# Two-block up products, and a block's products in pieces over more groups

### What does this kernel compute?

```python
# gnn(layernorm(x)), alpha = 0.5
hx = einsum('ni,rio->rno', x, weight)            # 8 relations
agg = segment_sum(hx[edge_type, src], dst, num_segments=6250)
x = x_in + agg * 0.5 ** 0.5 + h_bias + (x @ loop_weight) * 0.5 ** 0.5
# ffn(layernorm(x)), hidden width 1024, half of the nodes selected
w = x @ wr + br
sel_idx = top_k(w, 3125)[:3124]
y = (gelu(x[sel_idx] @ w1 + b1) @ w2 + b2) * w[sel_idx]
out = x_before_norm + zeros.at[sel_idx].set(y) + x
```

### What was edited?

Up products take two blocks at once (256 columns), in two halves that share the banks; relation products are split into four pieces of eight (with the loop products), down products into two pieces of four; the offsets in ticks grow to 20. The last block, 48, has no partner and is done alone among the radix rounds. The waits for `sum_taken` and `onehot_ready` go from TensorE to ScalarE's staging, and the waits for the weights go to their first use. `hidden` and `normed_t` are twice as wide; the radix rounds' `compared` lies in the one-hot buffer.

```diff
@@ -65,9 +65,10 @@
     KR = KC * R
     OPEN = P + W
     WAIT_CLEAR = 3
-    LOOP, LOOP_TAKE, CLOSE, CLEAR, RELATION, ENTER, DEVIATE, NORM = -1, 0, 1, 2, 2, 4, 5, 6
-    TURN, TURN_TAKE, UP, GELU, DOWN, LEAVE = 7, 8, 9, 10, 12, 13
-    TICKS = NG + LAG + LEAVE
+    LOOP, LOOP_TAKE, CLOSE, CLEAR, RELATION, ENTER, DEVIATE, NORM = 0, 1, 1, 2, 2, 6, 7, 8
+    TURN, TURN_TAKE = 9, 10
+    UP, GELU, DOWN, LEAVE = (12, 14), (13, 15), (16, 18), (18, 20)
+    TICKS = NG + LAG + LEAVE[1]
 
     def closing_group(b):
 
@@ -80,7 +81,8 @@
     closes = [closing_group(b) for b in range(NB)]
     closed_at = {g: b for b, g in enumerate(closes)}
     closing = {g + LAG: b for b, g in enumerate(closes)}
-    assert len(closing) == NB and NG % 2 == 0 and all(closes[b] + LEAVE < closes[b + 2] for b in range(NB - 2))
+    closing_two = {tick: b // 2 for tick, b in closing.items() if b % 2 == 1}
+    assert len(closing) == NB and NG % 2 == 0 and all(closes[b] + LEAVE[1] < closes[b + 2] + UP[0] for b in range(NB - 2))
     SELECTED = max(1, int(0.5 * N)) - 1
     SCALE = 0.7071067811865476
     EPS = 1e-5
...
@@ -512,6 +514,10 @@
 
             def stage_group(g):
 
+                if g >= 2:
+                    act.wait_ge(sum_taken, g - 1)
+                if g % 2 == 0:
+                    act.wait_ge(onehot_ready, min(g + LAG, NG - 1) // 2 + 1)
                 act.wait_ge(summed, g + 1)
                 nc.scalar.activation(stage[:, g % STAGES, :], banks[g % STAGES][:, 0:D], ACT.Copy).then_inc(staged, 1)
 
@@ -539,19 +545,20 @@
 
             def ffn_turn_take(b):
                 act.wait_ge(ffn_turned, b + 2)
-                act.wait_ge(ffn_up, b + 1)
-                nc.scalar.activation(normed_t[:, :, :].rearrange("p k n -> p (k n)"), banks[4][:, 0:D],
+                act.wait_ge(ffn_up, 2 * (b // 2) + 1)
+                nc.scalar.activation(normed_t[:, :, b % 2 * P:(b % 2 + 1) * P], banks[4][:, 0:D].rearrange("p (k n) -> p k n", k=KC),
                                      ACT.Copy).then_inc(ffn_norm_t, 1)
 
-            def ffn_activate(b, half):
+            def ffn_activate(u, half):
+                width = min(2, NB - 2 * u) * P
+                act.wait_ge(ffn_up, 2 * u + half + 2)
                 if half == 0:
-                    act.wait_ge(ffn_up, b + 2)
-                    act.wait_ge(ffn_down, b + 1)
-                for m in range(half * HC // 2, (half + 1) * HC // 2):
-                    last = nc.scalar.activation(hidden[:, m, :], banks[5 + m // 4][:, m % 4 * P:(m % 4 + 1) * P],
-                                                ACT.Gelu_apprx_tanh, bias=b1_col[:, m:m + 1])
-                if half == 1:
-                    last.then_inc(ffn_gelu, 1)
+                    act.wait_ge(ffn_down, 2 * u + 1)
+                for m in range(HC // 2):
+                    last = nc.scalar.activation(hidden[:, half * HC // 2 + m, 0:width],
+                                                banks[5 + m // 2][:, m % 2 * 2 * P:m % 2 * 2 * P + width],
+                                                ACT.Gelu_apprx_tanh, bias=b1_col[:, half * HC // 2 + m:half * HC // 2 + m + 1])
+                last.then_inc(ffn_gelu, 1)
 
             act.wait_ge(small_in, 16 * 5)
             act.wait_ge(tables_ready, 1)
@@ -571,8 +578,11 @@
                 if g - LOOP_TAKE in closing:
                     loop_take(closing[g - LOOP_TAKE])
                 for half in range(2):
-                    if g - GELU - half in closing:
-                        ffn_activate(closing[g - GELU - half], half)
+                    if (g - GELU[half]) in closing_two:
+                        ffn_activate(closing_two[g - GELU[half]], half)
+
+            for half in range(2):
+                ffn_activate(NB // 2, half)
 
         @block.tensor
         def _(pe):
...
@@ -645,8 +655,8 @@
             def sum_group(g):
 
                 slot = g % RING
-                if g % 2 == 0:
-                    pe.wait_ge(onehot_ready, g // 2 + 1)
+                if g == 0:
+                    pe.wait_ge(onehot_ready, 1)
                 pe.wait_ge(gathered[slot], 16 * J * (g // RING + 1))
                 for j in range(J):
                     last = nc.tensor.matmul(banks[g % STAGES][:, 0:D], onehot[0:EP, g % SLOTS, j, :],
@@ -655,8 +665,6 @@
 
             def turn_group(g):
 
-                if g >= 2:
-                    pe.wait_ge(sum_taken, g - 1)
                 pe.wait_ge(staged, g + 1)
                 for k in range(KC):
                     last = nc.tensor.transpose(banks[TURNS[g % 2]][:, k * P:(k + 1) * P],
@@ -671,17 +679,23 @@
                     last = nc.tensor.transpose(banks[4][:, k * P:(k + 1) * P], normed_x[:, k * P:(k + 1) * P], ident[:, :])
                 last.then_inc(loop_turned, 1)
 
-            def relation_products(b, k):
-
-                if k == 0:
+            def relation_products(b, piece):
+
+                k, half = piece // 2, piece % 2
+
+                if b == 0 and piece == 0:
+                    pe.wait_ge(rel_in, 16 * KC)
+                    pe.wait_ge(loop_in, 16)
+                if piece == 0:
                     pe.wait_ge(closed_ready, b + 1)
                     pe.wait_ge(loop_t_ready, b + 1)
-                for r in range(R):
+                for r in range(half * R // 2, (half + 1) * R // 2):
                     nc.tensor.matmul(banks[4][:, 0:D], closed[:, k * R + r, :], rel_sb[:, k, r * D:(r + 1) * D],
                                      start=(k == 0 and r == 0), stop=False)
-                last = nc.tensor.matmul(banks[4][:, 0:D], normed_x_t[:, k, :], loop_sb[:, k, :],
-                                        start=False, stop=(k == KC - 1))
-                if k == KC - 1:
+                if half == 1:
+                    last = nc.tensor.matmul(banks[4][:, 0:D], normed_x_t[:, k, :], loop_sb[:, k, :],
+                                            start=False, stop=(k == KC - 1))
+                if piece == 2 * KC - 1:
                     last.then_inc(agg_ready, 1)
 
             def ffn_turn(b):
@@ -690,50 +704,55 @@
                     last = nc.tensor.transpose(banks[4][:, k * P:(k + 1) * P], normed[:, k * P:(k + 1) * P], ident[:, :])
                 last.then_inc(ffn_turned, 1)
 
-            def ffn_first(b, first=0, past=HC):
-                if first == 0:
-                    pe.wait_ge(ffn_norm_t, b + 2)
-                    pe.wait_ge(ffn_done, 2 * b + 1)
-                for m in range(first, past):
+            def ffn_first(u, half):
+                width = min(2, NB - 2 * u) * P
+                if u == 0 and half == 0:
+                    pe.wait_ge(ffn_w_in, 32)
+                if half == 0:
+                    pe.wait_ge(ffn_norm_t, min(2 * u + 2, NB) + 1)
+                    pe.wait_ge(ffn_done, 4 * u + 1)
+                else:
+                    pe.wait_ge(ffn_gelu, 2 * u + 2)
+                for m in range(HC // 2):
+                    at = (half * HC // 2 + m) * P
                     for k in range(KC):
-                        last = nc.tensor.matmul(banks[5 + m // 4][:, m % 4 * P:(m % 4 + 1) * P],
-                                                w1_sb[:, k, m * P:(m + 1) * P], normed_t[:, k, :],
+                        last = nc.tensor.matmul(banks[5 + m // 2][:, m % 2 * 2 * P:m % 2 * 2 * P + width],
+                                                w1_sb[:, k, at:at + P], normed_t[:, k, 0:width],
                                                 start=(k == 0), stop=(k == KC - 1))
-                if past == HC:
-                    last.then_inc(ffn_up, 1)
+                last.then_inc(ffn_up, 1)
 
             def ffn_second(b, first=0, past=HC):
                 if first == 0:
-                    pe.wait_ge(ffn_gelu, b + 2)
+                    pe.wait_ge(ffn_gelu, 2 * (b // 2) + 3)
                 for m in range(first, past):
-                    last = nc.tensor.matmul(banks[5][:, 0:D], hidden[:, m, :], w2_sb[:, m, :],
+                    last = nc.tensor.matmul(banks[5 + b % 2][:, 0:D], hidden[:, m, b % 2 * P:(b % 2 + 1) * P], w2_sb[:, m, :],
                                             start=(m == 0), stop=(m == HC - 1))
                 if past == HC:
                     last.then_inc(ffn_down, 1)
 
-            pe.wait_ge(rel_in, 16 * KC)
-            pe.wait_ge(ffn_w_in, 32)
-            pe.wait_ge(loop_in, 16)
             for g in range(TICKS):
                 if LAG <= g < NG + LAG:
                     turn_group(g - LAG)
                 if g < NG:
                     sum_group(g)
-                for k in range(KC):
-                    if g - RELATION - k in closing:
-                        relation_products(closing[g - RELATION - k], k)
+                for piece in range(2 * KC):
+                    if g - RELATION - piece in closing:
+                        relation_products(closing[g - RELATION - piece], piece)
                 if g - TURN in closing:
                     ffn_turn(closing[g - TURN])
```

(34 more changed lines are left out.)

### Where does the old version spend its time?

How to read it: one execution, slowest core, us unless ns; L and a number is a source line. 1 busy time by engine, 2 the same in 40 slices (tenths; PEclk the granted TensorE clock), 3 DMA queues, 4 the chain that set the end, 5 groups by cost and what they waited for, 6 DMA issues and landing times.

```text
span 2167.8 us, 25059 instructions
## 1 busy us (share of the span) xinstructions
PE 1726.2 (80%) x8680; PEld 1464.2 (68%) x8680; DVE 778.3 (36%) x1714; ACT 700.1 (32%) x1341; POOL 1554.8 (72%) x1743
## 2 busy tenths in 40 slices
PE   1578888878888878887888887888888888888792
PEld 0366777767767767776676776777677677777671
DVE  6433333333343333333333324323333333333337
ACT  5323333323233332332332323333333233243240
POOL 3777777777777777777777777777777777777730
PEclk9899989999999998999999999999999999999995
DMA  9543443443343434333444334334434344333426
GB/s 327 147 115 113 117 114 113 116 114 115 112 117 114 114 115 113 116 117 112 114 116 115 115 112 117 114 113 116 116 113 116 113 115 116 115 114 115 117 80 213
DMA packets 119957, 265.50 MB, mean 122 GB/s; under 512 B 30197, under 2 KB 65764, under 8 KB 119832
## 3 DMA queue, kind: packets, MB, share of 16 engines
q0 software_dynamic: 79024, 219.70, 35.3%
q1 hardware_dynamic: 40808, 44.18, 6.2%
HBM read 244.52 MB, written 19.25 MB: 122 GB/s over the span
## 4 chain that ended last, share of the span: by engine, by line
POOL 56%; issue 19%; PE 16%; DMA 4%; DVE 3%; ACT 2%; POOLq 0%; DVEq 0%; ACTq 0%
POOL messages L414 56%; PE bank L652 6%; PE bank L680 4%; DMA messages<-normed_table,gather_rows 4%; PE bank L709 2%; PE bank L699 1%; DVE acc L1079 1%; ACT messages L485 1%; PE bank L662 1%; PE bank L682 1%; DVE routing L1039 0%; DVE routing L1041 0%; DMA messages<-in_x 0%; ACT hidden L551 0%; ACT L551 0%
## 5 line engine op out<-in xcount | busy, mean ns | idle before, releaser
L414 POOL DMA_INDIRECT messages<-normed_table,gather_rows x1614 | 1534.7, 951 | 518.4 <-issue 480.0
L652 PE MATMUL bank<-messages,onehot 128*128 128x256 f32 x3228 | 847.2, 401 | 343.4 <-DMA messages<-normed_table,gather_rows 331.8
L652 PEld LDWEIGHTS bank<-messages,onehot 128*128 128x128 f32 x3228 | 591.3, 197 | 459.6 <-DMA messages<-normed_table,gather_rows 188.0
L936 DVE SCALAR_TENSOR_TENSOR sums<-bank,regular,sums 128x256 f32 x538 | 260.1, 484 | 1283.8 <-PE bank L662 1269.6
L516 ACT ACTIVATE stage<-bank 128x256 f32<-128x256 f32 x538 | 207.0, 385 | 1370.3 <-PE bank L652 1369.7
L680 PE MATMUL bank<-rel_sb,closed 128*128 128x256 f32 x1568 | 354.9, 379 | 2.0 <-ACT closed L522 2.0
L680 PEld LDWEIGHTS bank<-rel_sb,closed 128*128 128x128 f32 x1568 | 297.5, 190 | 43.9 <-ACT closed L522 3.6
L857 DVE TENSOR_TENSOR onehot<-bank,keys 128x768 f32<-128x768 f32 x269 | 254.6, 947 | 7.4 <-ACT acc L558 7.4
L662 PE MATMUL bank<-ident,stage 128*128 128x128 f32 x1076 | 209.0, 277 | 0.8 <-ACT stage L516 0.8
L699 PEld LDWEIGHTS bank<-normed_t,w_sb 128*128 128x128 f32 x1568 | 203.3, 209 | 5.4 <-ACT normed_t L543 0.7
L709 PE MATMUL bank<-w_sb,hidden 128*128 128x256 f32 x784 | 201.6, 414 | 2.1 <-ACT hidden L551 1.7
(11 more groups left out here) (142 smaller groups left out, 514.8 us busy)
## 6 DMA issues: line engine op xcount, KB each, us to landing
messages<-normed_table,gather_rows POOLq DMA_INDIRECT x1614, 2.7
normed_x<-normed_table SPq DMA_DIRECT2D x49, 128.0 KB
residual<-resid SPq DMA_DIRECT2D x49, 128.0 KB
x_block<-in_x SPq DMA_DIRECT2D x48, 128.0 KB
node_out<-acc SPq DMA_DIRECT2D x12, 512.0 KB
messages<-in_x POOLq DMA_DIRECT2D x6, 896.0 KB, 10.8
normed_table<-messages SPq DMA_DIRECT2D x6, 896.0 KB, 8.7
messages<-residual SPq DMA_DIRECT2D x6, 896.0 KB, 11.7
```

What stands on the lines that cost most here:

```text
L414: pool.indirect_dma_start(messages[0:EP, g % RING, j * D:(j + 1) * D], None, table, bass.IndirectOffsetOnAxis(ap=gather_rows[0:EP, g, j:j ...
L652: last = nc.tensor.matmul(banks[g % STAGES][:, 0:D], onehot[0:EP, g % SLOTS, j, :], messages[0:EP, slot, j * D:(j + 1) * D], start=(j == 0 ...
L936: V.scalar_tensor_tensor(sums[:, :, to], banks[TURNS[g % 2]][:, 0:D].rearrange("p (n m) -> p n m", m=W), regular[:, 0:1], sums[:, :, to], ...
```

### How long did it take before?

| what | value |
|---|---|
| time, median of 3 runs (range) | 2168.97 us (2168.79 to 2170.08) |
| profiled execution: its own time; span of the profile | 2169.45 us; 2167.8 us |
| TensorE busy | 1726.2 us, 80% |
| TensorE weight loads busy | 1464.2 us, 68% |
| GpSimd busy | 1554.8 us, 72% |
| VectorE busy | 778.3 us, 36% |
| ScalarE busy | 700.1 us, 32% |
| mean granted TensorE clock | 0.945 |
| chain that ended last | GpSimd 56%, issue 19%, TensorE 16%, DMA 4%, VectorE 3%, ScalarE 2% |

### What happened to the run time?

The edit cost 0.59% of the run time.

The changed kernel takes 2182.57 us (median; 2181.95 to 2186.06), the kernel before on the same chip 2169.83 us. The ratio is 1.0059, with a 95% interval of 1.0048 to 1.0070: 12.7 us slower.

What follows compares the result with a forecast made beforehand. The prediction took GpSimd's gathers to bound the kernel nearly to the end, with about 0 us from a lighter TensorE. The tail's chained delays added 12 us, giving 2181 us, between 2174.5 and 2187.5 us; slower 0.88.

Steps and rivals of the forecast that it cites:

- gathers set the pace: Gathered stretch: GpSimd bounds the kernel nearly to the end; 1,614 gathers times 1.25 us, 2,018 us, from about 61 to 2,082 us.
- a lighter TensorE is worth nothing here: Gathered stretch: narrower bursts, half as many up matmuls and moved waits only lengthen TensorE's idle time, worth about 0 us.
- The terms of the tail: Behind the last gathered group: delays chained up to the first radix comparison, at about 2121.3 us instead of 2109.13; plus 12 us.
- Block 47's turn through ScalarE: Tail: it now stands behind block 48's close, so block 48's relation products start about 1.4 us later.
- The up half between the relation pieces: Tail: the last pair's first up half, about 3.7 us, lies between block 48's relation pieces, ending near 2105.7 us, 5.2 later.
- the second up half, its GELU and a table load: Tail: 3.6, 1.5 and 1.28 us precede block 48's deviation, so it is normalized at about 2113 us.
- the down products and leaves of the two blocks: Tail: VectorE leaves block 47 at 2119.4 us instead of 2105.3; the first radix comparison starts 1.9 us behind.
- The forecast's rival: Tail: lighter TensorE runs the pieces earlier and the reorder hides all but 2 us, 2171 us; same 0.08, faster 0.04.
- the order behind the first comparison is unchanged: Radix rounds: from the first radix comparison the order stays as before, leaving the total at plus 12 us.
- sixteen relation passes at 3.7 us: Tail: sixteen passes of 256 columns, the last pair's first up half, priced at about 3.7 us by the relation row.

### Why was the prediction right?

The forecast was 2181 us (2174.5 to 2187.5), slower by 12 us, all of it behind the last gathered group; measured were 2182.57 us, slower by 12.7 us. The main cause of the outcome is the order of the work behind the last group: the larger offsets put the feed-forward work of blocks 46 and 47 between block 48's relation products and in front of the radix rounds, on the path that sets the end. With the last nine blocks alone put back into the old order, and pairs and pieces kept in the other forty, the kernel took 2168.47 us, 0.9987 of the kernel before on the same chip (0.9978 to 0.9997). That run puts back offsets, one-block products and unsplit relation products together; their shares were not separated. The forecast's mechanism was right; that its sum came within 1 us of the measured difference is in part luck, as the points on the clock show.

Point by point:

- That gathers set the pace, so that a lighter TensorE is worth nothing here, was right. First gather to last gather took 2026.0 us before and 2025.7 us after, and with the moved waits alone the kernel took 2169.98 us against 2169.3 us on the same chip. The forecast let the gathers start at about 61 us and take 1.25 us each; the first one begins at 56.53 us, and one with its gap takes 1.255 us on average. The 12 us don't rest on this.
- The terms of the tail, each forecast beside the difference of the two profiles. Block 47's turn through ScalarE, now behind block 48's close: 1.4 and 1.6 us (from the close's end to the relation products, 0.05 us before, 1.64 us after). The up half between the relation pieces: 3.7 and 3.5 us. From the end of the relation products to the normalizing row, where the second up half, its GELU and a table load come first: about 2.4 and 2.5 us (4.44 us before, 6.93 us after). From there to the first radix comparison, with the down products and leaves of the two blocks (VectorE's rows that take the down products into the result) in front: 4.6 and 4.6 us (3.72 and 8.31 us). These four add up to 12.1 us. The two rows of before that the third and fourth start from:

```profile
2100.97 0.42 DVE L955 SCALAR_TENSOR_TENSOR x<-bank,x_block 128x256 f32<-128x256 f32 x1 [10.07 <-PE bank L682]
...
2105.41 0.41 DVE L967 TENSOR_SCALAR normed<-x,moments,rstd 128x256 f32<-128x256 f32 x1
```

- The forecast's rival, that the lighter TensorE runs these pieces early enough to hide all but 2 us, did not come: each piece began later, not earlier. That the order behind the first comparison is unchanged was not quite so, since block 48's second up half goes from round 1 to round 2; but from that comparison to the end of the span it is 58.7 us before and 59.1 us after.
- The last of the four terms was also taken away on the chip. With the two leaves moved behind the first round's counts (and block 48's up halves a round later for it), the interval fell from 8.31 to 3.73 us and the time to 2178.33 us, 1.0043 of the kernel before on its chip instead of 1.0059 (3.5 us by the ratios, whose intervals overlap). Part of the 4.6 us the leaves take back inside the round. The middle terms were not taken away one by one; they rest on the timelines.
- What the forecast missed is the clock. It priced sixteen relation passes at 3.7 us wherever they stand. Before, block 47's up products filled TensorE's time until block 48 was closed; now TensorE stands idle for 4.1 us ahead of block 48's loop turn there. The first half of block 48's relation products then took 5.79 us at a granted clock (TensorE's clock as a share of its full speed) of 0.63, instead of 3.72 us at 1.00 (start and end, length, busy us of PE, PEld, DVE, ACT, POOL, then granted clock, DMA share, GB/s; before, then after):

```profile
2092.89:2096.60 3.71, 3.71 (x17) 3.30 (x18) 0.00 (x0) 3.70 (x6) 0.00 (x0) 1.00 0.00 0
```

```profile
2097.30:2103.10 5.80, 5.80 (x17) 4.81 (x18) 0.00 (x0) 3.15 (x2) 0.00 (x0) 0.63 0.01 3
```

- This belongs to the new order: behind the same wait of 4.1 us that half took 5.14 us in the kernel with the leaves moved, and 5.94 us in the new order with one gather of three left out, where the old order with the same gather left out took 3.72 us.
- So the profiled pair differs by more than the medians. First comparison against first comparison it is 17.0 us: 12.1 us of order, 2.1 us of the slower first half, 1.9 us more from the last sums to the close, and 0.9 us because the last group's data landed later. The last two belong mostly to this execution, whose time was 4.4 us above its median: it waited 5.2 us ahead of the last sums, which then took 2.93 us instead of 1.56 us; they took 1.56 us again in the kernel with the leaves moved, and 2.49 us in a profile of the kernel before with the moved waits alone. In the pair with one gather of three left out, where the last sums wait for no data, the tail is 14.4 us longer: the same four terms add up to 12.1 us, and the first half is slower by 2.2 us. That the medians of the whole kernels differ by 12.7 us and not by some 14 us was not settled; what made up for the missed term is not known.
- The remark that the lighter TensorE is worth about nothing holds only where gathers set the pace. With one gather of three left out in both kernels, the new order took 1772.56 us, the old one 1802.05 us: 29.5 us less, one run each, and 44.2 us less up to the last sums. It comes mostly from waits, not from fewer passes: TensorE's busy time is 1608.1 us against 1610.6 us, while its wait of 56.2 us for GELU ahead of the down products shrank to 1.7 us and a new one of 30.5 us for the turned loop rows, ahead of the relation products, came up. So the gain that one expects of such a change is real, but in the whole kernel there was next to none of it to be had: there TensorE's wait for GELU ahead of the down products is 1.7 us before as after, and what it waits for is gathers, 331.8 us before and 341.0 us after.

### What carries over to other kernels?

Deeper pipelining lengthens the drain: what larger offsets win in the steady stretch has to be set against what they push behind the last group, and where another engine sets the pace only the drain is left. Walk the last unit of work through every engine's program order and ask at each step what stands in front of it that isn't needed yet; that sum, by rows of the old profile, gave 12 us here, where the profiles of two pairs of kernels show 12.1 us for the same terms. Look also for engines that the new order leaves idle in the drain: the 2 us that TensorE's lower clock cost behind such a wait were missing from the sum. Give the last units their own, shorter order, and switch far enough ahead: nine blocks from the end the old order restored the time, three blocks from the end the switch itself left TensorE 6 us late.

### What did the runs show of the hardware?

- TensorE's granted clock was lower where it waited more. From 800 to 1600 us it was 1.00 in the kernels with one gather of three left out, with TensorE 96 to 98% busy, and 0.95 to 0.96 in the whole kernels, waiting for gathers and 83 to 85% busy. At 1.00, the level of 2.4 GHz, six sum passes took 1.56 us; at 0.50, the level of 1.2 GHz, 2.93 us, and these came behind 5.18 us without a matmul.
- In these rows a float32 pass costs TensorE by its columns: 3.74 us for 32 of 128 columns, 3.62 us for 16 of 256. Halving the number of passes and of weight loads at the same columns won 3%.
- A load of ScalarE's function table took 1.28 us in every trace. The Trainium skill, in "ScalarE: Activation LUTs", section "What ACT_TABLE_LOAD costs", states about 1283 ns for the load, with which the traces agree, and about 1380 ns of draining on top, which they don't show: in the changed kernel a GELU ended at 2115.93 us, the load ran from 2115.94 to 2117.22 us, and the next activation began at 2117.24 us.
